# Key stacks, last-pair sums, keys of element 3 and expert results placed elsewhere in a two-layer attention and expert kernel

## The diff under test

The loads of the four half key stacks stand behind the second weights of slots 2 to 5, and the queue's loop is written out. A slot's result transposes are issued between the second and third quarter of the next slot's up product; each half of a result is signalled, and waited for, by itself. The keys of element 3 are projected right behind the second pair's queries; these now use bank 1, and wait for the copied values, and the clock-keeping matmuls ahead of the head scores go from 14 to 4. Residual add, moments and norm of the last token pair move from ahead of the head maxima into the steps of element 0, as do their two reciprocal roots on GpSimd. The clearing of bank 6 comes earlier; the output bias and the rest of the keys of element 3 stand behind the eighth maximum.

```diff
         PARTS = nth_part(*SPLITS[-1])
-        Q_BANK = (5, 6, 2, 2)
+        Q_BANK = (5, 1, 2, 2)
         TWO_BANKS = 6 * NH
...
                 store_keys(b)
-            for b in range(2):
-                sp.wait_ge(S[f"k_saved{b}"], 16)
-                for g in range(DC):
+            for s in range(2, NE):
+                u, b, g = s % 2, (s - 2) // DC, s % DC
+                sp.wait_ge(F[0]["x_free"], s - 1)
+                load_tokens(0, s, u)
+                sp.wait_ge(F[0]["up"], 4 * (s - 1))
+                load_first(0, s, u)
+                sp.wait_ge(F[0]["down"], s - 1)
+                load_second(0, s, u)
+                if b < 2:
+                    sp.wait_ge(S[f"k_saved{b}"], 16)
                     load_key_stack(b, g)
-            load_slots_rest(0)
             sp.wait_ge(S["table_set"], 1)
...
-                pool.wait_ge(F[0]["y_sb"], s + 1)
-                plain(pool)
                 for g in range(2):
+                    pool.wait_ge(F[0]["y_sb"], 2 * s + g + 1)
                     pool.indirect_dma_start(
...
-                pool.wait_ge(F[1]["y_sb"], s + 1)
-                plain(pool)
                 for g in range(2):
+                    pool.wait_ge(F[1]["y_sb"], 2 * s + g + 1)
                     pool.indirect_dma_start(
...
                 pool.sem_inc(S["refills_done"], 1)
-            for s, u, it in pairs(pool):
-                put_results(s, u)
+            for s in range(NE):
+                put_results(s, s % 2)
...
-            for b in range(B):
+            for b in range(B - 2):
                 rsqrt(2, b)
...
                 if b == 0:
+                    for n in range(B - 2, B):
+                        rsqrt(2, n)
                     out_bias(1)
...
             pool.wait_ge(R[1]["saved"], 16 * B)
-            for s, u, it in pairs(pool):
-                add_results(s, u)
-                added(u, it)
+            for s in range(NE):
+                add_results(s, s % 2)
+                added(s % 2, s // 2)
...
-            def slot_up(k, s, u, it):
+            def slot_up(k, s, u, it, results_of=None):
+
...
                 for q in range(FC // 2):
+                    if q == 2 and results_of is not None:
+                        slot_results(k, results_of, 1 - u)
                     for r in range(2):
...
                 slot_down(k, 0, 0, 0)
-                slot_up(k, 1, 1, 0)
-                slot_results(k, 0, 0)
+                slot_up(k, 1, 1, 0, 0)
                 slot_tokens(k, 2, 0, 1)
...
                     for u in range(2):
-                        slot_up(k, it * 2 + u, u, it)
-                        slot_results(k, it * 2 + u - 1, 1 - u)
+                        slot_up(k, it * 2 + u, u, it, it * 2 + u - 1)
                         slot_tokens(k, it * 2 + u + 1, 1 - u, it + u)
                         slot_down(k, it * 2 + u, u, it)
-                slot_up(k, NE - 2, 0, NE // 2 - 1)
-                slot_results(k, NE - 3, 1)
+                slot_up(k, NE - 2, 0, NE // 2 - 1, NE - 3)
                 slot_tokens(k, NE - 1, 1, NE // 2 - 1)
                 slot_down(k, NE - 2, 0, NE // 2 - 1)
-                slot_up(k, NE - 1, 1, NE // 2 - 1)
-                slot_results(k, NE - 2, 0)
+                slot_up(k, NE - 1, 1, NE // 2 - 1, NE - 2)
                 slot_down(k, NE - 1, 1, NE // 2 - 1)
...
                 pe.wait_ge(S["q_xTs"], 2 * p + 2)
+                if p == 1:
+                    pe.wait_ge(S["v_sb"], 2 * B)
                 for o in range(DC):
...
             last.then_inc(S["bo_ps"], 1)
+            for o in range(DC):
+                keys(3, o)
...
             pe.wait_ge(S["pick_made"], 1)
-            pe.wait_ge(S["part_r"], nth_part("q", 0))
-            keep_clock(14, 5)
-            pe.wait_ge(S["v_sb"], 2 * B)
+            pe.wait_ge(S["part_r"], nth_part("q", 1))
+            keep_clock(4, 5)
             for h in range(AHEAD):
...
                     keep_clock(1, 5)
-                if h == HPC:
-                    keys(3, 0)
-                    keys(3, 1)
             pe.wait_ge(S["bo_sb"], 1)
...
             pe.wait_ge(S["strips_clear"], 1)
+            pe.wait_ge(S["part_r"], nth_part("q", 0))
             maxes_turn(0, 0)
...
                 if not (isinstance(s, int) and s < 2):
-                    dve.wait_ge(F[k]["y_sb"], s - 1)
+                    dve.wait_ge(F[k]["y_sb"], s * 2 - 2)
                 v.tensor_copy(meta[u][:], xtok[u][:, :, D:D + 2]).then_inc(F[k]["x_free"], 1)
...
                 for g in range(2):
-                    last = v.tensor_scalar(ytok[u][:, g, :], bank[6 + u][0:HC, g * D:(g + 1) * D],
-                                           meta[u][:, g, 1:2], None, ALU.mult)
-                last.then_inc(F[k]["y_sb"], 1)
+                    v.tensor_scalar(ytok[u][:, g, :], bank[6 + u][0:HC, g * D:(g + 1) * D],
+                                    meta[u][:, g, 1:2], None, ALU.mult).then_inc(F[k]["y_sb"], 1)
...
             queries_moments(0)
+            v.memset(bank[6][:], 0.0).then_inc(S["strips_clear"], 1)
             queries_norm(0)
...
             rest("q", 1)
-            queries_add(3)
             low("q", 1)
-            dve.wait_ge(S["part_r"], nth_part("q", 1))
-            v.memset(bank[6][:], 0.0).then_inc(S["strips_clear"], 1)
-            queries_moments(3)
-            dve.wait_ge(S["bo_ps"], 1)
-            v.tensor_tensor(b_attn[:, 1], bank[7][0:T, 0:D], b_attn[:, 1], ALU.add).then_inc(S["bo_sb"], 1)
-            queries_norm(3)
...
                 head_max(0, h)
-                if h == HPC + 1:
+                if h == HPC - 1:
+                    dve.wait_ge(S["bo_ps"], 1)
+                    v.tensor_tensor(b_attn[:, 1], bank[7][0:T, 0:D], b_attn[:, 1], ALU.add).then_inc(S["bo_sb"], 1)
                     rest("k", 3)
...
                             low("k", 3)
+                        if i == 5:
+                            queries_add(3)
+                        if i == 6:
+                            queries_moments(3)
+                        if i == 8:
+                            queries_norm(3)
                         if i == 9:
...
```

## The computation

```python
x = x + _L0_xattn_ref(_layernorm(x), ctx_1024, ctx_1024, _lenS2, _lenS2, L0_xattn_W, L0_xattn_b)
# best expert of each token: h = gelu(t @ w1[e] + b1[e]); y = h @ w2[e] + b2[e]; y * probability
x = x + _L0_ffn_ref(_layernorm(x), switch_w, switch_b, w1, b1, w2, b2)
# 16 heads of 16: q = x @ Wq.T + bq; k, v from ctx; softmax(q k / 4) v; @ Wo.T + bo
x = x + _L1_xattn_ref(_layernorm(x), ctx_1024, Wq, bq, Wk, bk, Wv, bv, Wo, bo)
# two experts for each token, at most 140 tokens an expert:
# buf = the tokens of each expert; h = relu(x_pad[idx] @ w1 + b1); out = h @ w2 + b2
# final[idx] += out * weight
x = x + _L1_ffn_ref(_layernorm(x), gate_w, gate_b, w1, b1, w2, b2)
```

## Baseline

| what | before |
|---|---|
| median of 3 runs | 450.19 us (449.81 to 452.78) |
| profiled execution: its time | 450.08 us |
| profiled execution: its span | 448.4 us |
| busy PE, PEld | 397.8 us (89%), 337.4 us (75%) |
| busy DVE, ACT, POOL | 193.9 us (43%), 180.9 us (40%), 124.5 us (28%) |
| chain that ended last, by engine | PE 67%, DVE 11%, DMA 8%, issue 5%, POOL 3% |
| granted TensorE clock, mean | 0.954 of full speed |

### One profiled run, no edit

How to read it: one execution, slowest core, us unless ns; L and a number is a source line. 1 busy time by engine, 2 the same in 40 slices (tenths; PEclk the granted TensorE clock), 3 DMA queues, 4 the chain that set the end, 5 groups by cost and what they waited for, 6 DMA issues and landing times.

```text
span 448.4 us, 9438 instructions
## 1 busy us (share of the span) xinstructions
PE 397.8 (89%) x3445; PEld 337.4 (75%) x3445; DVE 193.9 (43%) x678; ACT 180.9 (40%) x502; POOL 124.5 (28%) x222
## 2 busy tenths in 40 slices
PE   7999889959999996987899999999998799999970
PEld 4777667859999995863777777678776469999960
DVE  5357454511112120376668686787783311112110
ACT  2334325322343332351565566555665104243330
POOL 3644241011312213223311330313321210432342
PEclk9999899988999999888999999999999599999995
DMA  8998013999878720227785687678600016879621
GB/s 269 377 412 328 21 31 114 200 278 319 291 285 278 281 104 8 83 60 208 271 202 136 154 206 160 165 207 209 143 10 15 13 40 213 296 259 291 197 26 13
DMA packets 35117, 80.41 MB, mean 179 GB/s; under 512 B 11106, under 2 KB 22805, under 8 KB 30338
## 3 DMA queue, kind: packets, MB, share of 16 engines
q1 hardware_dynamic: 30882, 74.50, 53.5%
q0 software_dynamic: 4032, 4.97, 4.8%
q10 hardware_dynamic: 160, 0.37, 0.3%
HBM read 66.06 MB, written 15.04 MB: 181 GB/s over the span
## 4 chain that ended last, share of the span: by engine, by line
PE 67%; DVE 11%; DMA 8%; issue 5%; POOL 3%; ACT 2%; SPq 2%; ACTq 0%; POOLq 0%; DVEq 0%
PE bank L852 14%; PE bank L842 14%; PE bank L721 4%; PE bank L953 4%; PE bank L982 4%; DVE head_max L1730 3%; PE bank L704 3%; PE bank L967 3%; PE bank L970 3%; DMA xtok<-slot_tokens 3%; PE bank L648 2%; DMA slot_tokens<-xpair,pos 2%; PE bank L1000 2%; PE bank L745 2%; PE bank L860 2%
## 5 line engine op out<-in xcount | busy, mean ns | idle before, releaser
L852 PE MATMUL bank<-query_split,w 128*128 128x140 f32 x576 | 74.3, 288 | 0.0
L1730 DVE TENSOR_REDUCE head_max<-bank 112x1 f32<-112x375 f32 x128 | 67.2, 541 | 14.6 <-PE bank L953 13.9
L842 PE MATMUL bank<-queries_rest,w 128*128 128x140 f32 x576 | 71.7, 283 | 1.3 <-DVE queries_rest L1527 1.3
L852 PEld LDWEIGHTS bank<-query_split,w 128*128 128x128 f32 x576 | 71.9, 195 | 0.0
L1290 ACT ACTIVATE probsT<-bank 125x336 f32<-125x336 f32 x128 | 56.6, 450 | 36.4 <-PE bank L970 35.0
L842 PEld LDWEIGHTS bank<-queries_rest,w 128*128 128x128 f32 x576 | 69.9, 190 | 1.6 <-issue 1.6
L1213 ACT ACTIVATE query_split<-bank,small 128x140 f32<-128x140 f32 x144 | 46.6, 374 | 38.6 <-PE bank L842 38.6
L1539 DVE TENSOR_SCALAR xpair<-bank,slot_meta 70x256 f32<-70x256 f32 x36 | 15.7, 476 | 106.4 <-PE bank L860 106.4
L953 PE MATMUL bank<-key_stack,query_stack 128*112 128x375 bf16 x128 | 43.8, 348 | 8.5 <-DVE head_max L1730 8.2
L970 PEld LDWEIGHTS bank<-query_stack,key_stack 128*125 128x125 bf16 x384 | 42.2, 137 | 2.7
L970 PE MATMUL bank<-query_stack,key_stack 128*125 128x112 bf16 x384 | 42.0, 218 | 0.0
(11 more groups left out here) (197 smaller groups left out, 556.9 us busy)
## 6 DMA issues: line engine op xcount, KB each, us to landing
w<-in_L_up SPq DMA_DIRECT2D x18, 1024.0 KB, 5.9
w<-in_L_down SPq DMA_DIRECT2D x18, 1024.0 KB, 5.3
key_stack<-key_parts SPq DMA_DIRECT2D x32, 281.2 KB, 4.7
key_parts<-key_split SPq DMA_DIRECT2D x8, 562.5 KB, 5.0
ctx<-in_ctx_rows SPq DMA_DIRECT2D x8, 384.0 KB, 10.1
key_stack<-key_parts SPq DMA_DIRECT2D x16, 187.5 KB, 4.8
query_stack<-query_parts SPq DMA_DIRECT2D x32, 84.0 KB, 3.9
xtok<-slot_tokens SPq DMA_DIRECT2D x18, 142.2 KB
```

What stands on the lines that cost most here:

```text
L842: last = mm(bank[1 + q][:, r * CAP:(r + 1) * CAP], w1[u][:, c, f * P:(f + 1) * P], xsT[u][:, c, :], start=(c == 0), stop=(c == 1))
L852: last = mm(bank[5][:, d * CAP:(d + 1) * CAP], w2[u][:, f, d * P:(d + 1) * P], hT[:, f, :], start=(f == 0), stop=(f == FC - 1))
L1730: v.tensor_reduce(hmax[g][:, j:j + 1], bank[score_bank(b * NH + h)][0:T, 0:KL], axis=AX.X, op=ALU.max).then_inc(S["h_max"], 1)
```

## A guess before measuring

TensorE was taken to set the pace, waiting for loads in the first experts and VectorE ahead of the head scores. Gains of 7.3 + 2 + 1 = 10.3 us off 450.19 gave 439.9 us, range 436.5 to 446.0.

## On the chip

The edit saved 1.2% of the run time.

The changed kernel takes 444.35 us (median of 4 runs, 442.22 to 448.64) against 450.00 us (median of 4) for the kernel before: 5.7 us less, a ratio of 0.9884 with a 95% interval of 0.984 to 0.9927. Forecast were 439.9 us, in a range of 436.5 to 446.0.

What follows compares the result with a forecast made beforehand.

Steps and rivals of the forecast that it cites:

- largest step: First experts: key stacks behind slots 2 to 5's weights remove slot 2's token wait and most clock loss, 7.3 us.
- no new wait: First experts: the 3 MB of keys compete with weights loaded a slot ahead, without adding any wait.
- The strongest way to the other side: First experts: key loads delay tokens and weights of slots 3 to 6, 13.6 us lost against 10.3 gained, 453.5 us.
- The second term: Ahead of the head scores: first transposed scores 3 us earlier, 1 us returns inside element 0, net 2 us gained.
- 1 us comes back: Inside element 0: the last pair's moved VectorE work sometimes holds up TensorE, returning 1 us of the gain.
- The third term: End: earlier results and separately released first half shorten the last slot's accumulate wait of 2.67 us, gaining 1.0 us.

## Afterwards

### Why the prediction was right on the whole, and wrong in its largest step

The forecast was 439.9 us, within 436.5 to 446.0, and faster by over 1% with a chance of 0.85. Measured were 444.35 us, 1.2% faster: inside the range, with a bit over half of the forecast gain (5.7 of 10.3 us), and with the largest of three terms missing.

The step that failed: "With the key stacks behind the weights of slots 2 to 5 the tokens are issued before them, the gap goes, and with it most of the clock loss", 7.3 us, and "those are loaded a slot ahead; I expect no new wait". The price of the gap was about right. With the key stacks taken out of the first experts altogether and issued behind them, that stretch was 86.6 us, 7.3 us below the kernel before and 6.7 us below the kernel that differs only in having the stacks ahead of slot 2 (93.3 us). The failed part is "no new wait". Between the slots the stacks meet weights that take the DMA engines for 0.8 of their time, as the trace shows without the stacks. In the changed kernel the engines are at 0.99 from 90 to 146 us, and tokens land 11 and 16 us behind their issue. Three waits that sum to 6.1 us and one down product at the lower clock take back the 4.9 us wait and its slow product: the stretch was 95.0 us, 1.1 us longer than before. With the stacks put back ahead of slot 2 and all else as changed, the kernel took 445.9 us, with the same ratio to before as the whole change (0.9885 and 0.9884, each within 0.4 to 0.8%), and the stretch was 93.3 us.

What I had not weighed is the idle time that the old order used: before, the stacks were issued from 80 to 88 us, when the experts had little else to load, and the engines were at 0.94 of their time from 78 to 90 us; in the changed kernel they are at 0.52 there. The wait on slot 2 was the price of 3 MB, and moving it past that stretch only moved the price.

The Trainium skill, page "DMA: Bandwidth & Descriptors", section "Queues, rings and completion order", says that each DMA engine consumes the descriptors of a ring in their order. By that rule tokens of 142 KB wait for the megabytes ahead of them, and the trace agrees (11.0 us for such a load). The order was not the cause, though: with the tokens issued ahead of each stack the stretch was 96.1 us, and TensorE waited 6.8 us for weights, tokens and a VectorE that itself had waited 13.3 us for a scatter. The DMA engines' time is the limit.

The strongest way to the other side (key loads hold back the loads of slots 3 to 6, 13.6 us lost, 453.5 us) had the right mechanism at too large a price: against the kernel without the stacks in the experts it was 8.4 us. The forecast put this cost at nothing.

The second term, "Net 2 us" ahead of the head scores, was too small. That stretch fell from 51.2 to 47.8 us, and was 47.5 to 47.9 us in three further kernels with this part, one of which had this part alone and took 445.6 us. This is the main cause of the measured outcome: the profiled execution is 3.4 us shorter once its first stretch, ahead of the change, is taken off, and this stretch alone is 3.4 us shorter (+1.1 us in the experts and -1.1 us at the end cancel). No kernel undid the whole part with the rest of the change kept. The first transposed scores came 4.6 us earlier, not 3. Putting back the last pair's sums alone costs 1.3 us of these; putting back the keys of element 3 and the ten clock-keeping matmuls alone costs 2.2 us. Of the remaining 1.1 us, 0.7 us stands in six head scores that took 3.80 us before, at a granted clock of 0.60, and 3.11 us after, at 1.00, as with either part put back. The forecast had no term for this. The rest lies in the two parts together, or in the smaller moves that were not undone (the clearing of bank 6, the output bias).

"The same VectorE work returns inside element 0, where VectorE has gaps but also holds TensorE up at times: 1 us comes back" had the right size and the wrong reason. Element 0 did run 1.1 us longer. But with the keys of element 3 put back and the sums still inside it, it was as short as before (15.0 against 14.9 us). In its place stands TensorE's clock: the granted clock averaged 0.68 over the first 4.6 us of element 0 in the changed kernel, a mixture of 1.2 and 2.4 GHz, and 1.00 before and in both kernels with one part put back, where the same work took 3.7 to 3.8 us. So the slow phase moved: before it lay in the head scores, after it lies in element 0. All four kernels that have both moves and issue the key stacks ahead of or inside the first experts show it there (0.68 to 0.79). Why it falls there is open: TensorE waited 1.45 us right ahead of element 0 in each of these four, and just as long with the sums put back, where the clock stayed at 1.00. The Trainium skill, page "TensorE: Matmul & The Clock Gate", section "Part 1: The HAM clock gate (the "warmup" mystery)", tells of two states, 1.2 and 2.4 GHz, set by how busy the engine has been. The trace agrees: the granted clock was 0.50 from 213 to 216 us and 1.00 from 217 to 220 us, and the first of these products took 0.49 us in the changed kernel and 0.31 us before.

The third term, 1.0 us at the end, where the accumulate of the last slot had waited for the one before it, was right in size: 1.1 us in the two profiles. With the results late again and the stacks put back the end still was 0.65 us shorter than before, so that only 0.4 us are shown to come from the earlier release. The other 0.6 us, the accumulate's wait of 2.09 instead of 2.67 us for the one before it, came without the early release, and its cause is open.

Open: the traces place 3.4 us, the medians differ by 5.7 us. The stretch ahead of slot 0, untouched on its path, took 79.1 to 83.2 us over eight traces, and the profiled execution of the changed kernel had 2.0 us more of it than that of before. That execution was also the slowest of its four, 4.3 us above their median. Whether the medians differ by that first stretch too can't be told from one trace each.

### What to carry to other kernels

A bulk load that delays a small urgent one takes its DMA time wherever it stands; before moving it, compare the busy share of the DMA engines in the stretch it leaves and in the one it enters, and prefer the place where the engines would be idle. Here it left a stretch where they then fell to 0.52 and entered one at 0.8, and its cost in the experts rose from 6.7 to 8.4 us. When a wait behind a saturated queue is removed, look for the next load of the same queue, and for engines that wait for indirect stores.

### What the runs showed of the hardware that was not expected

- Scatters issued by GpSimd suffer from loads issued by SyncE: from 100 to 136 us their median from issue to landing was 3.1 us in the kernel before and 4.6 us with the key stacks behind the experts, 7.7 us with the stacks between the slots, and 9.3 us with the tokens issued first, where VectorE stood 13.3 us on one of them.
- The mean rate hides saturation: from 100 to 136 us both the kernel before and the one after moved 299 GB/s, but the engines' busy share was 0.84 in the one and 1.02 in the other, since the key stacks use more engine time per byte than the weights. With almost nothing but stacks moving, from 82 to 90 us of the kernel before, a share of 1.00 moved 218 GB/s; without any, from 100 to 136 us of the kernel that loads them behind the experts, a share of 0.80 moved 288 GB/s.
- A phase of granted clock 0.5 can move or vanish with small reorderings: it lay in the head scores before (0.60 over 3.8 us, behind a wait of 2.83 us) and with the key stacks loaded behind the experts (0.63 over 8.9 us, behind 4.03 us), in element 0 in four kernels (behind waits of 0.48 and 1.45 us), and nowhere from the first head score through the first 15 us of element 0 with the sums put back (waits of 1.66 and 1.45 us) or with the keys of element 3 put back (0.48, 0.48 and 1.06 us). With one trace of each kernel, which move decides it, or whether it varies between executions, was not settled.
